# Double buffers in the last layer, a bias moved off TensorE, and a larger scratch for dynamic DMAs

**Trace summary.** How to read it: one execution, slowest core, us unless ns; L and a number is a source line. 1 busy time by engine, 2 the same in 40 slices (tenths; PEclk the granted TensorE clock), 3 DMA queues, 4 the chain that set the end, 5 groups by cost and what they waited for, 6 DMA issues and landing times.

```text
span 6315.1 us, 88013 instructions
## 1 busy us (share of the span) xinstructions
PE 4057.6 (64%) x21135; PEld 3392.0 (54%) x21135; DVE 2954.0 (47%) x6723; ACT 1029.1 (16%) x3122; POOL 4489.8 (71%) x4210
## 2 busy tenths in 40 slices
PE   3343345666666655555568888888866666666663
PEld 3333334566666533333357888887644445454443
DVE  5555555555555565555555555555631112112113
ACT  2222223000000100000021111111322222222222
POOL 7777775677777677777756777776158888888882
PEclk7665656655555655556579999999765555555556
DMA  4111111111111211111125555554035555555553
GB/s 156 52 52 52 52 52 55 51 51 51 51 52 52 65 53 52 53 52 52 53 85 150 150 150 152 150 154 125 12 58 72 70 72 72 69 72 73 69 69 90
DMA packets 553803, 484.83 MB, mean 77 GB/s; under 512 B 101081, under 2 KB 480345, under 8 KB 553762
## 3 DMA queue, kind: packets, MB, share of 16 engines
q0 software_dynamic: 226304, 272.90, 21.4%
q1 hardware_dynamic: 321074, 208.24, 11.2%
q10 hardware_dynamic: 6384, 3.21, 0.2%
HBM read 399.56 MB, written 84.39 MB: 77 GB/s over the span
## 4 chain that ended last, share of the span: by engine, by line
DMA 31%; POOL 24%; PE 24%; issue 15%; ACT 3%; DVE 2%; ACTq 1%; DVEq 0%; POOLq 0%; SPq 0%
POOL space L537 19%; DMA sums<-R,RX 16%; PE ps L1399 7%; DMA space<-table,IX 7%; POOL sums L591 4%; DMA space<-in_x,IX 4%; DMA space<-table_p,IX 3%; PE ps L1551 2%; PE ps L1552 2%; PE ps L1561 2%; PE ps L1570 2%; PE ps L1550 2%; ACT space L637 2%; PE ps L1620 1%; PE ps L1433 1%
## 5 line engine op out<-in xcount | busy, mean ns | idle before, releaser
L537 POOL DMA_INDIRECT space<-table,IX x1664 | 1582.7, 951 | 614.9 <-issue 535.0
L1399 PE MATMUL ps<-space 128*128 128x128 f32 x4992 | 1141.1, 421 | 1088.8 <-ACT space L637 574.7
L1399 PEld LDWEIGHTS ps<-space 128*128 128x128 f32 x4992 | 1068.3, 325 | 1158.5 <-issue 867.2
L591 POOL DMA_INDIRECT sums<-R,RX x832 | 1287.9, 1548 | 275.0 <-issue 225.9
L1002 DVE TENSOR_TENSOR acc<-acc,ps 128x128 f32 x2496 | 717.0, 287 | 934.5 <-PE ps L1399 676.9
L537 POOL DMA_INDIRECT space<-table_p,IX x832 | 785.1, 944 | 352.1 <-issue 262.7
L537 POOL DMA_INDIRECT space<-in_x,IX x832 | 789.1, 948 | 271.4 <-issue 265.1
L1650 PE MATMUL ps<-Mw,ET 128*128 128x128 f32 x1664 | 428.2, 438 | 490.9 <-ACT Mw L839 490.9
L1303 DVE TENSOR_TENSOR ET<-ps,srcF 128x512 f32<-128x512 f32 x208 | 143.9, 692 | 1178.4 <-PE ps L1650 1172.7
L1650 PEld LDWEIGHTS ps<-Mw,ET 128*128 128x128 f32 x1664 | 368.0, 326 | 550.7 <-ACT Mw L839 412.2
L615 ACT COPY IX<-srcI 128x8 int32 (+1 forms) x418 | 81.3, 195 | 2758.0 <-DMA space<-table,IX 2004.7
(11 more groups left out here) (199 smaller groups left out, 5490.6 us busy)
## 6 DMA issues: line engine op xcount, KB each, us to landing
space<-in_edge_attr_t SPq DMA_DIRECT2D x104, 512.0 KB
space<-table_q SPq DMA_DIRECT2D x832, 64.0 KB
space<-table_x SPq DMA_DIRECT2D x832, 64.0 KB
space<-table,IX POOLq DMA_INDIRECT x1664, 2.5
space<-in_x,IX POOLq DMA_INDIRECT x832, 2.5
space<-table_p,IX POOLq DMA_INDIRECT x832
sums<-R,RX POOLq DMA_INDIRECT x832, 3.3
sums<-zeros SPq DMA_DIRECT2D x30, 320.0 KB, 4.7
```

The costliest lines, as they stand in the source:

```text
L537: pool.indirect_dma_start(G[b][:, j, :], None, table, bass.IndirectOffsetOnAxis(ap=IX[b][:, j:j + 1].bitcast(u32), axis=0),).then_inc(gath ...
L591: pool.indirect_dma_start(sums_d[table], bass.IndirectOffsetOnAxis(ap=RX[q % 2][:, j:j + 1].bitcast(u32), axis=0), R[q % 2][:, j, :], None ...
L1399: last = mm(bank(2 * b, 2)[:, j * P:(j + 1) * P], rows[:, j, :], O[b][:, j, :], start=True, stop=True)
```

**Timings so far.**

| what | value |
|---|---|
| median of three runs | 6303.4 us (6300.57 to 6309.35) |
| profiled execution | 6316.93 us, span 6315.1 us |
| busy, share of the span: PE / DVE / ACT / POOL | 64% / 47% / 16% / 71% |
| L537, gathers by POOL: 1664 + 832 + 832 | 1582.7 + 785.1 + 789.1 us |
| L591, scatters by POOL: 832 | 1287.9 us |
| chain that ended last | DMA 31%, POOL 24%, PE 24%, issue 15% |

**Reference program.**

```python
# layer 0
msgs = edge_val[:, None] * x[edge_src]
h = jax.ops.segment_sum(msgs, edge_dst, num_segments=N_NODES)
out = jax.nn.relu(jnp.einsum('nd,od->no', h, W) + b)
# layer 1: two graph convolutions, normalised by the degrees
# layer 2: an MLP on every edge (edge features, both end nodes), summed by destination, then an MLP on every node
# layer 3
msgs = edge_val[:, None] * x[edge_dst]
h1 = jax.ops.segment_sum(msgs, edge_src, num_segments=n)
degree = jax.ops.segment_sum(edge_val, edge_src, num_segments=n)
h1 = h1 / (degree[:, None] + 1e-06)
out = jnp.concatenate([x, h1], axis=1) @ W
# the model: four times
x = _layernorm(x + layer(x, ...), axis=-1)
```

**Change tried.** The work tiles `V` and `rooms` are given up. During the node MLP they lie in `space`, in the last layer in `acc`, and the turned rows of layer 2 lie in `acc` too, whose clearing moves behind the last use of them. In the last layer the loaded sums and the results have two tiles each, and the loops of SyncE, ScalarE, VectorE and GpSimd are unrolled. Layer 0's bias is subtracted with its sign turned from the residual input (X + b) during the sums, and the ReLU becomes a maximum with -b: max(h, -b) + (X + b). The bias matmul is gone, and VectorE makes two passes in place of one. The scratch for dynamic DMAs is 32768 bytes.

```diff
@@ -127,7 +127,7 @@
                        .rearrange("p (a b) -> p a b", b=P) for n in range(3)]
         PQ = in_space(0, GROUP, 2 * P)
         HD = in_space(0, 4, SPAN)
-        SG = in_space(0, TABLES, SPAN)
+        SG = [in_space(b * TABLES * SPAN, TABLES, SPAN) for b in range(2)]
         S1 = acc[:, 0:SPAN]
         IX = [sb(f"IX{b}", [P, HALF], i32) for b in range(2)]
         rows3 = [sb(f"rows3{b}", [3, HALF * P], bf16) for b in range(2)]
@@ -164,13 +164,14 @@
         g_var, g_sd, g_rstd, g_shift = ([in_stage(280 + z * 120 + n * MOST, MOST) for z in range(2)] for n in range(4))
         g_y, g_a = in_stage(450, MOST), in_stage(460, MOST)
         firstF = stage[0:1, 0:CHUNKS]
-        V = sb("V", [P, GROUP, P])
-        rooms = sb("rooms", [P, 5 * GROUP, P])
-        A, T, TX, XT_room, B = (rooms[:, n * GROUP:(n + 1) * GROUP, :] for n in range(5))
-        XT = XT_room.rearrange("p a b -> p (a b)")
-        HT = V[:].rearrange("p a b -> p (a b)")
-        repeats = HT[:, 0:CHUNKS]
-        low_bits, high_bits = src_low[:, 0:CHUNKS], HT[:, 0:CHUNKS]
+        T, A, V, B = (in_space((4 + n) * SPAN, GROUP, P) for n in range(4))
+        XT = space[:, 8 * SPAN:9 * SPAN]
+        T_end, TX, A_end, B_end = (acc[:, (1 + n) * SPAN:(2 + n) * SPAN].rearrange("p (a b) -> p a b", b=P)
+                                   for n in range(4))
+        XT_end, HT_end = (acc[:, (5 + n) * SPAN:(6 + n) * SPAN] for n in range(2))
+        repeats = dst_low[:, 0:CHUNKS]
+        low_bits, high_bits = src_low[:, 0:CHUNKS], space[:, 4 * HALF * P:4 * HALF * P + CHUNKS]
+        minus_b0 = sb("minus_b0", [P, P])
         dstF = stage[:, 0:CHUNKS]
 
         stats = [sb(f"stats{n}", [P, GROUP, 6]) for n in range(2)]
@@ -265,9 +266,9 @@
         r_ready = sem("r_ready")
         scattered = [sem(f"scattered{j}") for j in range(TABLES)]
         r_free = sem("r_free")
-        sums_in = sem("sums_in")
+        sums_in = [sem(f"sums_in{b}") for b in range(2)]
         sums_used = sem("sums_used")
-        out_stored = sem("out_stored")
+        out_stored = [sem(f"out_stored{b}") for b in range(2)]
 
         block = ctx.enter_context(nc.Block())
 
@@ -311,11 +312,7 @@
             return Mw[u % 2] if s == 1 else A_units[u % len(A_units)]
 
         def XT_unit(u):
-            n = len(unit_blocks(u))
-            if u < 2 * len(Win):
-                return Win[u // 2][:, UNIT * (u % 2):UNIT * (u % 2) + n, :]
-            at = UNIT * (u - 2 * len(Win))
-            return rooms[:, at:at + n, :]
+            return unit_acc(u).rearrange("p (a b) -> p a b", b=P)
 
         def group_of(u):
             return min(u // 2, LAST_HALVES - 1)
@@ -506,16 +503,17 @@
             for j in range(TABLES):
                 sp.wait_ge(scattered[j], 16 * len(range(j, STEPS * BATCH, TABLES)))
             def load_sums(g):
-                sp.wait_ge(sums_used, g)
+                if g >= 2:
+                    sp.wait_ge(sums_used, g - 1)
                 for t in range(TABLES):
                     rows = sums_d[t][0:NODES, :].rearrange("(b p) d -> p b d", p=P)
-                    sp.dma_start(SG[:, t, :].rearrange("p (a b) -> p a b", b=P),
-                                 rows[:, ds(g * GROUP, GROUP), :]).then_inc(sums_in, 16)
-
-            load_sums(0)
-            with sp.Fori(1, GROUPS) as g:
+                    sp.dma_start(SG[g % 2][:, t, :].rearrange("p (a b) -> p a b", b=P),
+                                 rows[:, g * GROUP:(g + 1) * GROUP, :]).then_inc(sums_in[g % 2], 16)
+
+            for g in range(GROUPS):
                 load_sums(g)
-            sp.wait_ge(out_stored, 16 * GROUPS)
+            for b in range(2):
+                sp.wait_ge(out_stored[b], 16 * len(range(b, GROUPS, 2)))
 
 
         @block.gpsimd
@@ -600,7 +598,9 @@
                     scatter_batch(i, q)
             for q in range(STEPS - ROUNDS * ROUND):
                 scatter_batch(ROUNDS, q)
-            with pool.Fori(0, GROUPS) as g:
+            for g in range(GROUPS):
+                if g >= 1:
+                    pool.wait_ge(t_ready[4], g)
                 rsqrt(5, g, 0)
                 shifts(5, g, g, 0)
 
@@ -866,17 +866,18 @@
             def evacuate_last(g):
                 act.wait_ge(turned[4], g + 1)
                 act.wait_ge(product[4], g)
-                nc.scalar.copy(XT[:], bank(2, 2)[:, 0:SPAN])
-                nc.scalar.copy(HT[:], bank(4, 2)[:, 0:SPAN]).then_inc(acc_set[4], 1)
+                nc.scalar.copy(XT_end, bank(2, 2)[:, 0:SPAN])
+                nc.scalar.copy(HT_end, bank(4, 2)[:, 0:SPAN]).then_inc(acc_set[4], 1)
 
             def finish(g):
-                normalise(A, A, 5, g, 0).then_inc(t_ready[4], 1)
+                rows = (A_end, B_end)[g % 2]
+                normalise(rows, rows, 5, g, 0).then_inc(t_ready[4], 1)
                 act.wait_ge(t_ready[4], g + 1)
-                act.dma_start(out.rearrange("(b p) d -> p b d", p=P)[:, ds(g * GROUP, GROUP), :], A[:]
-                              ).then_inc(out_stored, 16)
+                act.dma_start(out.rearrange("(b p) d -> p b d", p=P)[:, g * GROUP:(g + 1) * GROUP, :], rows[:]
+                              ).then_inc(out_stored[g % 2], 16)
 
             evacuate_last(0)
-            with act.Fori(0, GROUPS - 1) as g:
+            for g in range(GROUPS - 1):
                 evacuate_last(g + 1)
                 finish(g)
             finish(GROUPS - 1)
@@ -944,7 +945,8 @@
 
                 dve.wait_ge(loaded, 16 * N_LOADS)
                 nc.vector.tensor_scalar(minus_b2[:], vec[:, VB2E, :], -1.0, None, ALU.mult)
-                nc.vector.tensor_copy(T[:, 0, :], eb2[:, 0:1].broadcast_to([P, P])).then_inc(setup_dloc, 1)
+                nc.vector.tensor_scalar(minus_b0[:], vec[:, VB0, :], -1.0, None, ALU.mult)
+                nc.vector.tensor_copy(stage[:, 0:P], eb2[:, 0:1].broadcast_to([P, P])).then_inc(setup_dloc, 1)
                 dve.wait_ge(setup_tr, 2)
                 step(nc.vector.tensor_tensor(vec[:, VB3, :], vec[:, VB3, :], bank(5)[:, 0:P], ALU.add))
 
@@ -1008,7 +1010,7 @@
 
             def sums(k):
 
-                per = 2 * (HALF + (1 if k == 1 else 0) + (4 if k == 2 else 0)) + (1 if k == 1 else 0)
+                per = 2 * (HALF + (1 if k == 1 else 0) + (4 if k == 2 else 0)) + (1 if k < 2 else 0)
                 for b in range(2):
                     make_onehot(k, 0, b)
                 if k == 0:
@@ -1028,6 +1030,9 @@
                         if k < 2:
                             tally_hot(k, i, b)
                         make_onehot(k, i + 1, b)
+                    if k == 0:
+
+                        step.go(nc.vector.tensor_tensor(x_block(i), x_block(i), minus_b0[:], ALU.subtract))
                     if k == 1:
 
                         step.go(nc.vector.scalar_tensor_tensor(x_block(i), x_block(i), root[:, ds(i, 1)],
@@ -1047,14 +1052,16 @@
                 if u >= before:
                     dve.wait_ge(t_ready[s], u - before + 1)
                 if s == 0:
-                    last = nc.vector.scalar_tensor_tensor(to, product_u, 0.0, unit_of(X, u), ALU.max, ALU.add)
+                    nc.vector.tensor_tensor(to, product_u, over(minus_b0[:], len(at)), ALU.max).then_inc(product_read[s], 1)
+                    dve.wait_ge(product_read[s], u + 1)
+                    step(nc.vector.tensor_tensor(to, to, unit_of(X, u), ALU.add))
                 else:
                     for j, n in enumerate(at):
                         last = nc.vector.scalar_tensor_tensor(to[:, j, :], product_u[:, j, :], dinv[:, n:n + 1],
                                                               vec[:, VB1, :] if s == 1 else X[:, n, :],
                                                               ALU.mult, ALU.add)
-                last.then_inc(product_read[s], 1)
-                dve.wait_ge(product_read[s], u + 1)
+                    last.then_inc(product_read[s], 1)
+                    dve.wait_ge(product_read[s], u + 1)
                 if s == 1:
                     dve.sem_inc(post_ready[1], 1)
                     return
@@ -1168,13 +1175,13 @@
             last_sums(2)
 
 
-            dve.wait_ge(product[2], UNITS)
-            step(nc.vector.memset(acc[:], 0.0))
             step(nc.vector.tensor_scalar(repeats, repeats, 1.0, None, ALU.min))
             dve.wait_ge(t_ready[2], UNITS)
             step(nc.vector.tensor_scalar(dstF, srcF[:], -1.0, trash[:, 0:1], ALU.mult, ALU.add))
             step(nc.vector.tensor_tensor(dstF, dstF, repeats, ALU.mult))
             nc.vector.tensor_tensor(rowI[:], dstF, srcF[:], ALU.add).then_inc(row_index, 1)
+            dve.wait_ge(q_product, UNITS)
+            step(nc.vector.memset(acc[:], 0.0))
             for b in range(4):
                 dve.wait_ge(q_stored[b], stores(b, 4))
 
@@ -1312,30 +1319,32 @@
 
             def mean_rows(g):
 
-                dve.wait_ge(sums_in, g * (16 * TABLES) + 16 * TABLES)
```

(33 more changed lines are left out.)

**Estimate beforehand.** The prediction took GpSimd's indirect DMAs to bound most of the kernel, none of them removed. From 6303.4 us it took 28 for the last layer and 19 for layer 0's end: 6256 us, likely 6238 to 6276.

**After the run.** Run time went down by 1.2%.

| | before | changed |
|---|---|---|
| median | 6303.9 us (6300.57 to 6309.35) | 6232.43 us (6230.57 to 6233.57) |
| profiled execution, span | 6316.93, 6315.1 us | 6230.57, 6228.3 us |

The ratio is 0.9883, with a 95% interval of 0.9867 to 0.9899: 71.5 us faster. The profiled execution of before happened to lie 13 us above its median, so the two traces stand 86.8 us apart.

A forecast was written before the change was run, and what follows sets the result against it.

The forecast's parts named there:

- the last layer: Last layer: each group waits for the previous store; double tiles cut six periods from 13.7 to 9.4 us, saving 28 us.
- the end of layer 0: Last six half-iterations of layer 0: without bias matmuls, five periods lose net 3.4 us each, saving 19 us with the tail.
- the scratch: GpSimd's indirect DMAs: larger scratch finds nothing to relieve, gaps being 0.32 us each and at most 3.0; 0 us.
- the tail: End of the last layer: the last store wait becomes about 2 us shorter, counted within the 28 us.
- The moved clearing of `acc`, the extra subtraction and the second pass: Memset fits under the wait for reloaded tables, subtraction hides behind gathers; VectorE passes at layer 0's end 0.7 us each.
- The strongest case for slower: Indirect DMAs: larger scratch makes each of 3,328 take 20 ns longer, 67 us, giving 6323 us; chance of slower 0.03.

**Why the prediction was wrong: a sum of waits hid 21 long ones.**

The time fell by 71.5 us, from 6303.9 to 6232.4. Three stretches did it, by the traces: the last layer with its double tiles (35.2 us shorter), the gathers of layers 0 to 2 with the larger scratch (33.6) and GpSimd's wait behind layer 0 without the bias matmul (17.5). The two traces stand 86.8 us apart, the medians 71.5, so these are shares of the traces. Forecast were 47 us: 28 from the last layer, 19 from the end of layer 0 and nothing from the scratch, which gave 6256 us, likely 6238 to 6276.

- **The step that failed is the scratch, put at 0.** The prediction gave the larger scratch for dynamic DMAs nothing, because GpSimd's waits without a releaser come to 1062.7 us in 3276, 0.32 us each. A mean that close to the usual 0.30 looked like a constant cost of issuing. It held 21 gaps of 2.0 to 2.2 us, one after every 112 gathers or so, in the three layers that the gathers bound. With 16384 bytes put back into the changed kernel in place of 32768, and nothing else, they returned and it took 6267.2 us, against 6240.4 us with 24576 bytes on the same chip. The kernel before with 24576 bytes and no other change went from 6316.1 to 6279.2 us, 36.9 us (25 to 47), and its layer 0 gathers ended at 1048.3 us instead of 1060.8. In the traces of before and after, the gathers of the three layers are 33.6 us shorter. This share of the 71.5 us measured was missing from the sum. The longest wait of the row, 3.0 us, nearly ten times the mean, was there to be seen and was read only as a bound; it is one of the gaps of this kind, in the edge layer.
- **End of layer 0: right in mechanism and nearly in size.** TensorE and VectorE alternate there. Without two bias matmuls of 2.07 us a half-iteration takes 12.0 us in place of 15.1, means of the last five: 3.2 less, where 3.4 was forecast. And GpSimd's wait for the last table rows fell from 56.5 to 39.0 us: 17.5 where 19 were forecast. With the matmul and the single VectorE pass put back, and nothing else, the wait was 56.5 us again.
- **Last layer: right in mechanism, too small in size.** A group was said to wait for the store of the one before, and two result tiles and two load tiles to save 28 us; they saved 35.2 in the traces. The period was put at 9.4 us to allow for evacuations and matmuls at a low clock; the clock granted over these six groups was 0.73 of full speed before and 0.92 in the changed kernel. The period is 8.5 to 8.9 us, VectorE's own work, in four of the six, and 8.9 in the mean only because the others are 5.1 us, with both loads there, and 13.5, with a wait of 4.95 us for TensorE. Six groups gained 29.0 us rather than 26. That every group waited for a store was misread: of the six, two of 10 us waited for their loads, and four of 14.8 to 16.0 for the store; the 13.7 us used is their mean. It cost the sum nothing, for the six groups' 82.1 us were taken whole. Past the seventh scaled tile the tail fell from 25.1 to 18.8 us, 6.3 rather than 2, because two waits for stores lay in it (2.42 and 7.67 us), not a part of one. The result tile carries most of it: with it single again, the stretch from the last scatter to the end takes 115.9 us against 87.1, with a wait of 6.75 us for the store; with only the load tile single it takes 100.0 us. The loops of this layer were unrolled in the same change, and no run took that part alone; the loop left VectorE 0.16 us without a releaser in a group of the trace before, 1 us in six.
- **The moved clearing of `acc`, the extra subtraction and the second pass** were forecast to stay hidden. The memset (5.39 us) runs from 3262.3 to 3267.7, and TensorE's first edge product starts at 3271.7, behind a window load of `table_q`: it stayed hidden. The gathers of layer 0, beside which the subtraction runs, keep 0.30 us between them; with the bias matmul back and the subtraction and the second pass taken out they took no less time (1045.4 us against 1041.5).
- **The strongest case for slower**, a longer issue of each indirect DMA, did not show: 944 ns at the median before and after.

With a term of 34 us for the gaps the forecast would have been 6222 us, 10 below the measurement instead of 24 above it; the range ended at 6238, its lower end, and the measured 6232.4 lay 6 us outside.

The gap's cause beyond that is not shown. It comes after 113 gathers of each layer and then after every 112, and a layer has 832, so the count starts anew with each layer. The 832 indirect scatters of the kernel before, one each 1.85 us, have no such gap: none inside their stream is over 0.5 us. What GpSimd does in the gap, and why half as much room again removes it, stays open.

**What to carry to other kernels.**

Where an engine issues thousands of like instructions and bounds a stage, look at the single gaps between them, not at their mean: a wait that comes at a fixed count (here 112 gathers) is worth a run in which the size of a buffer is changed and nothing else. The last layer's mean hid the same: groups of 10 and of 15 to 16 us stood in it as 13.7 each. If a kernel's time lies in indirect DMAs of GpSimd and SBUF has room, try a larger scratch for dynamic DMAs by itself; 8192 bytes more were worth 0.57% here (0.4 to 0.75). At the end of a kernel with few groups, a result tile that waits for its own store (6.8 us in the groups of 15 us) is worth doubling before the load tile.

**What the runs showed that was not expected.**

The gap after every 112 gathers cost time only in the layers bound by gathers. In the edge layer too the trace of before has it seven times, at the same counts, with 2.2 to 3.0 us:

```profile
3453.75 0.94 POOL L537 DMA_INDIRECT space<-table_p,IX  x1 [2.23 <-issue]
...
4189.06 0.94 POOL L537 DMA_INDIRECT space<-table_p,IX  x1 [3.02 <-issue]
```

The changed kernel has none at these counts. But the layer's gathers took 1093.7 us before and 1097.9 after: there GpSimd also waits for TensorE (39.2 us in 19 waits before), and both traces have gaps of 2 us and more at the starts of half-iterations, so the time that the gaps gave back went into other waits.

The store that the single result tile waits for took longer in the groups that still had sums to load. From issue to landing, in the chain that ended last in the kernel before:

```profile
6242.24 7.11 DMA out_x<-rooms
...
6257.91 7.40 DMA out_x<-rooms
...
6273.87 7.09 DMA out_x<-rooms
...
6289.53 2.74 DMA out_x<-rooms
```

Each of the first three was issued 1.4 or 1.5 us behind the end of a reduction, which releases the next load; at the last no load was left. With one result tile and two load tiles the stores took 7.2, 6.6 and 6.7 us, and 3.0 after the last load. That the loads slow the stores is argued from this timing; no run took them apart.

The node MLP between edge layer and last layer, from the last `table_p` gather to the first scatter, took 252.7 us in the changed kernel and 236.8 in the one with a single load tile, though its instructions are the same in both; over six runs with these instructions it was 236.8 to 254.0. The two kernels' windows from 4 us behind that last gather, first the changed one, then the other (window, its length, busy us and count of PE, PEld, DVE, ACT and POOL, granted clock, DMA share, GB/s):

```profile
4350.00:4560.00 210.00, 180.95 (x867) 126.36 (x865) 133.38 (x492) 71.83 (x121) 29.34 (x25) 0.83 0.05 13
```

```profile
4352.00:4562.00 210.00, 163.90 (x881) 112.23 (x879) 143.72 (x535) 71.83 (x121) 32.02 (x27) 0.92 0.05 13
```

The granted clock of TensorE was 0.83 of full speed in one and 0.92 in the other, means of the two levels that these traces have, 0.50 (in the changed kernel from 4400 to 4410 us) and 1.00 (from 4430 to 4480 us). TensorE was busy longer for fewer instructions (180.95 us for 867 against 163.90 for 881). Each kernel was traced once, so whether executions of one kernel differ as much is not shown by traces; the four executions with 24576 bytes ran from 6217.7 to 6245.3 us. A difference of 16 us in one stage is as large as what single load tiles or a bias matmul cost, so those were read from the stretch that they change, and not from the whole time alone.
